# Instruction queues of tiles 1 to 3 laid out anew in a splat and wavelet-convolution kernel

**Profile.** One profiled execution on the slowest core, in us unless ns is written; L12 is line 12 of the kernel. 1 busy time (PEld: TensorE's weight loads), 2 busy tenths in 40 slices (PEclk: granted clock), 3 DMA queues, 4 the chain that ended last, 5 costly groups with the idle time before them and its releaser, 6 DMA issues.

```text
span 227.5 us, 3447 instructions
## 1 busy us (share of the span) xinstructions
PE 197.9 (87%) x1329; PEld 127.7 (56%) x1329; DVE 193.9 (85%) x243; ACT 118.7 (52%) x225; POOL 114.6 (50%) x79
## 2 busy tenths in 40 slices
PE   1005998999859999999989999999979999999991
PEld 1004886788647887878744455444534445544460
DVE  2986999999997974999999999599997999815764
ACT  2575996606747637604199864682248422732230
POOL 0498999700960027000008996727995999105000
PEclk9999999999997999999999999999999999999999
DMA  6999700000017072000000099999657694994475
GB/s 162 221 239 214 158 3 0 3 0 12 4 29 190 3 149 61 0 0 3 0 0 0 4 205 210 229 176 225 154 114 154 160 194 80 216 173 92 104 182 156
DMA packets 12036, 24.34 MB, mean 107 GB/s; under 512 B 5602, under 2 KB 6772, under 8 KB 10996
## 3 DMA queue, kind: packets, MB, share of 16 engines
q1 hardware_dynamic: 8756, 19.48, 39.2%
q10 hardware_dynamic: 3264, 4.65, 9.3%
HBM read 5.84 MB, written 4.72 MB: 46 GB/s over the span
## 4 chain that ended last, share of the span: by engine, by line
PE 49%; DVE 28%; POOL 9%; ACT 5%; DMA 4%; issue 2%; SPq 2%; DVEq 0%; ACTq 0%
PE psum L1051 23%; PE psum L979 21%; DVE psum L1235 18%; POOL kt L561 9%; DMA x_sb<-in_x_dram 4%; PE psum L942 3%; DVE x_sb L1140 2%; DVE xt_u L1256 2%; ACT cst L745 1%; SPq L437 1%; DVE x_sb L1299 1%; DVE small L1089 1%; ACT xt_u L781 1%; DVE hp L392 1%; DVE hp L391 1%
## 5 line engine op out<-in xcount | busy, mean ns | idle before, releaser
L1051 PE MATMUL psum<-xt_u,cv_t 128*128 128x480 f16 (+1 forms) x540 | 104.3, 356 | 2.6 <-ACT xt_u L781 2.6
L1051 PEld LDWEIGHTS psum<-xt_u,cv_t 128*128 128x128 f16 x540 | 52.6, 98 | 53.7 <-ACT xt_u L781 2.0
L979 PE MATMUL psum<-kt,xt_u 128*128 128x280 f16 (+14 forms) x648 | 75.8, 275 | 1.1 <-POOL kt L561 1.0
L979 PEld LDWEIGHTS psum<-kt,xt_u 128*128 128x128 f16 x648 | 59.3, 99 | 15.4 <-POOL kt L561 1.4
L1235 DVE SCALAR_TENSOR_TENSOR psum<-xh_t,dwc,psum 128x768 f32<-128x768 f32 (+1 forms) x36 | 64.8, 1820 | 3.3 <-ACT psum L770 2.6
L801 ACT ACTIVATE kt<-psum,small 128x10 f32<-128x10 f32 (+7 forms) x78 | 28.3, 450 | 34.3 <-PE psum L1051 34.3
L730 ACT ACTIVATE r_sb<-psum,small 128x480 f32<-128x480 f32 (+1 forms) x20 | 11.9, 638 | 24.0 <-PE psum L979 24.0
L1235 DVE SCALAR_TENSOR_TENSOR acc<-xh_t,dwc,acc 128x768 f32<-128x768 f32 (+1 forms) x12 | 21.7, 1836 | 3.1 <-ACT acc L770 2.9
L383 POOL TENSOR_TENSOR r_sb<-x_sb 128x1152 f32<-128x1152 f32 x2 | 5.3, 2642 | 30.7 <-DVE x_sb L1140 30.7
L942 PE MATMUL psum<-cst,xh_t 128*128 128x128 f32 x72 | 13.4, 314 | 5.9 <-DVE xt_u L1129 2.6
L609 POOL TENSOR_TENSOR hp<-kt 128x1152 f32<-128x1152 f32 x3 | 9.0, 3016 | 18.1 <-DMA kt<-kt 18.1
(11 more groups left out here) (136 smaller groups left out, 215.0 us busy)
## 6 DMA issues: line engine op xcount, KB each, us to landing
ht<-hp SPq DMA_DIRECT2D x16, 288.0 KB, 5.2
kt<-kt ACTq DMA_DIRECT2D x12, 288.0 KB, 5.3
r_sb<-x_sb SPq DMA_DIRECT2D x12, 288.0 KB, 7.6
out_dram<-r_sb SPq DMA_DIRECT2D x12, 288.0 KB, 4.0
x_sb<-in_x_dram SPq DMA_DIRECT2D x4, 576.0 KB, 13.7
x_sb<-in_x_dram SPq DMA_DIRECT2D x4, 288.0 KB, 5.4
x_sb<-in_x_dram SPq DMA_DIRECT2D x4, 192.0 KB, 7.5
cvw<-in_L_conv_cv_w_dram SPq DMA_DIRECT2D x1, 576.0 KB, 16.4
```

The source lines that it names most:

```text
L979: last = pe.matmul(o[:, lo - r0:hi - r0, c0:c1], xt[:, xs, t % 2, n, :], src[:, lo - ROWS[a][0]:hi - ROWS[a][0], :], start=(first and (xs, ...
L1051: last = pe.matmul(o[:, h0 - r0:h1 - r0, c0:c1], cv_t[:, ws, t, :], u[:, b % 2, us, h0 + dr:h1 + dr, c0 + dc:c1 + dc], start=(t == TAP_ORD ...
```

**Timings so far.**

| what | value |
|---|---|
| median of 3 runs | 229.89 us (229.80 to 229.92) |
| the profiled execution's own time | 229.32 us |
| its span in the trace | 227.5 us |
| TensorE matmuls busy | 197.9 us (87%) |
| VectorE busy | 193.9 us (85%) |
| ScalarE busy | 118.7 us (52%) |
| GpSimd busy | 114.6 us (50%) |
| chain that ended last | PE 49%, DVE 28%, POOL 9%, ACT 5%, DMA 4% |

**Task.**

```python
x = x + splat(gn(x), sigma_x, sigma_y, opacity)   # every pixel of a 48x48 patch spreads a 21x21 Gaussian, clip to 0..1
x = x + wavelet(gn(x), dw, pw, cv)                # Haar DWT, depthwise 3x3, pointwise, 3x3 conv, exact GELU, inverse DWT

# splat:   out = clip(einsum('bpc,phw->bchw', pixels * opacity, gaussians), 0, 1)
# wavelet: t = conv3x3(pointwise(depthwise3x3(dwt(x)))); x += idwt(gelu(t))
```

**Modification.** The same operations run on the same engines; the order in their queues differs. TensorE takes the turns at other places between the chunks (one table instead of two), the exchange and the moments one chunk later, and the weights two and three chunks later. VectorE computes the moments of pair 1 directly behind its statistics; the remainders of tile 2 stand ahead of and between the sums of tile 1, where they followed the first of them; the weights' scaling moves behind the remainders of tile 3, and the remainders of the weights behind the last taps. ScalarE normalises pair 1 and takes the turns of tile 2 before most clips of tile 1, the squares later, and the second image's subbands behind a clip of tile 3.

```diff
--- before.py
+++ after.py
@@ -298,11 +298,12 @@
             return [g for g, (r0, r1) in enumerate(SPLAT_GROUPS) if max(r0, w0) < min(r1, w1)]
 
 
-        FIRST_TURNS = {0: 3, 6: 4}
-        NEXT_TURNS = [{6: 0, 8: 1, 9: 2, 12: 3, 13: 4}, {12: 0, 13: 1, 14: 2, 16: 3, 17: 4},
-                      {3: 0, 4: 1, 5: 2, 7: 3, 8: 4}, {}]
-        TURN_WEIGHTS, FUSE_WEIGHTS = (3, 1), (3, 6)
-        EXCHANGE, MOMENTS, MOMENTS_IN = (1, 6), (2, 9), (0, 3)
+        TURNS_AFTER = {(0, 0): [(0, 3)], (0, 6): [(0, 4), (1, 0)], (0, 8): [(1, 1)], (0, 9): [(1, 2)],
+                       (0, 12): [(1, 3)], (0, 13): [(1, 4)],
+                       (1, 10): [(2, 0), (2, 1), (2, 2)], (1, 14): [(2, 3)], (2, 2): [(2, 4)],
+                       (2, 5): [(3, 0), (3, 1)], (2, 9): [(3, 2)], (2, 10): [(3, 3)], (2, 11): [(3, 4)]}
+        TURN_WEIGHTS, FUSE_WEIGHTS = (3, 3), (3, 9)
+        EXCHANGE, MOMENTS, MOMENTS_IN = (1, 7), (2, 10), (0, 3)
 
         HI_AFTER = {4: [(0, 2)], 5: [(0, 3)], 9: [(0, 4), (1, 0)], 13: [(1, 1)], 14: [(1, 2)],
                     16: [(1, 3)], 17: [(1, 4)]}
@@ -832,27 +833,31 @@
             clip_low(0, 1)
             for g in range(2, NG):
                 clip_low(0, g)
+            normalise(1, 0)
+            pixels_hi(2, 0)
+            normalise(1, 1)
+            pixels_hi(2, 1)
             clip_low(1, 0)
+            clip_low(1, 1)
+            pixels_hi(2, 2)
             squares(0, 0)
+            pixels_hi(2, 3)
+            clip_low(1, 2)
+            clip_low(1, 3)
+            clip_low(1, 4)
+            pixels_hi(2, 4)
             squares(0, 1)
-            clip_low(1, 1)
-            normalise(1, 0)
-            for m in range(TB):
-                pixels_hi(2, m)
-                if m == 1:
-                    normalise(1, 1)
             squares(1, 0)
-            for g in range(2, NG):
-                clip_low(1, g)
             pixels_hi(3, 0)
             squares(1, 1)
-            for m in range(1, TB):
-                pixels_hi(3, m)
+            pixels_hi(3, 1)
+            pixels_hi(3, 2)
             clip_low(2, 0)
+            pixels_hi(3, 3)
             clip_low(2, 1)
+            pixels_hi(3, 4)
             normalise_subbands(0)
             tap0(0)
-            normalise_subbands(1)
             for g in range(2, NG):
                 clip_low(2, g)
             act.wait_ge(wtr_done, len(W_BANKS))
@@ -860,13 +865,14 @@
                 act.activation(cv_mid[:, P * taps[0]:P * (taps[-1] + 1)], bank_tr[m][:, 0:len(taps) * P],
                                ACT.Copy).then_inc(mid_done, 1)
             clip_low(3, 0)
+            normalise_subbands(1)
+            clip_low(3, 1)
             for m, taps in enumerate(W_BANKS):
                 act.wait_ge(fused_done, m + 1)
                 if m == 0:
                     act.activation(edge_w[0:KE, :], bank_edge, ACT.Copy)
                 act.activation(cv_t[:, 0, taps[0]:taps[-1] + 1, :].rearrange("p t o -> p (t o)"),
                                bank_tr[m][:, 0:len(taps) * P], ACT.Copy).then_inc(w_hi_done, 1)
-            clip_low(3, 1)
             clip_low(3, 2)
             depth_hi(0)
             clip_low(3, 3)
@@ -1011,10 +1017,8 @@
             for t in range(TILES):
                 for n in range(CH):
                     splat(t, n)
-                    if t == 0 and n in FIRST_TURNS:
-                        turn(0, FIRST_TURNS[n])
-                    if n in NEXT_TURNS[t]:
-                        turn(t + 1, NEXT_TURNS[t][n])
+                    for tile, m in TURNS_AFTER.get((t, n), []):
+                        turn(tile, m)
                     if (t, n) == EXCHANGE:
                         exchange(1)
                     if (t, n) == MOMENTS:
@@ -1366,29 +1370,34 @@
             dve.wait_ge(x_in[2], 32 * PB)
             link(records(1, 0, 2 * SP, 0))
             pixel_stats(1, bn1)
+            pixel_moments(1)
             residual(0, 0)
             residual(0, 1)
             dve.wait_ge(x1_done, 2)
             row_sums(dve, 0).then_inc(rows_done, 1)
-            pixel_moments(1)
+            pixels_lo(2, [0, 1])
             pointwise_weights()
+            pixels_lo(2, [2])
             residual(1, 0)
+            pixels_lo(2, [3])
             sums(1, 0)
-            pixels_lo(2)
+            residual(1, 1)
+            sums(1, 1)
+            pixels_lo(2, [4])
+            pixels_lo(3, [0])
             full_scales()
-            residual(1, 1)
-            pixels_lo(3, range(1))
-            sums(1, 1)
-            pixels_lo(3, range(1, 3))
+            pixels_lo(3, [1, 2])
+            image_moments(0)
+            pixels_lo(3, [3])
+            residual(2, 0)
+            pixels_lo(3, [4])
             full_weights()
-            image_moments(0)
-            pixels_lo(3, range(3, TB))
-            residual(2, 0)
-            depthwise(0)
-            weights_lo()
+            depthwise(0, 1, 3)
             residual(2, 1)
+            depthwise(0, 3)
             for g in range(PARTS):
                 last_tap(0, g)
+            weights_lo()
             for g in range(PARTS):
                 depth_lo(0, g)
             gelu_bias()
```

**Forecast.** TensorE was taken to nearly set the pace, with VectorE close beside it, so both had to shorten. Taps 3 to 4 us earlier were to bring first quotient and tail some 3.3 us forward: 226.6 us, range 225.0 to 228.6.

**After the run.** Run time went up by 0.84%.

The changed kernel takes 231.83 us (median of 9 runs, 230.72 to 233.59) against 229.92 us for the kernel before in the same comparison (229.06 to 230.50): ratio 1.0084, interval 1.0058 to 1.0110. It is 1.9 us slower, where 3.3 us less had been forecast. The profiled execution took 232.06 us with a span of 230.3 us, 2.8 us above the span before. Of these, 0.6 us had accrued before the change acts: the statistics of pair 1 end at 50.90 us instead of 50.30.

The account below looks back on a forecast made before the run.

Parts of the forecast that it names:

- The 3.29 us of waits on TensorE will mostly go; the turns of tile 2 wait some 0.3 us: TensorE's 0.97 us wait for pair 1's pixels and 2.32 us for tile 2's remainder mostly vanish; new turn waits cost 0.3.
- The residual that now meets GpSimd is slower by under 1 us: On VectorE, the residual newly running beside GpSimd was to lose under 1 us.
- The slow clock goes with the stops: On TensorE, about 1.2 us of lower granted clock behind the second gap was to go with the 3.29 us.
- The moments wait some 0.7 us for the third turn of tile 3 to leave their bank: On TensorE, pair 0's moments need that turn out of their bank, a new wait of some 0.7 us.
- Apart, the column sums save 3.5 us: On VectorE, two column sums no longer beside GpSimd's were to save about 3.5 us.
- Earlier work fills the 2.94 us ahead of the taps: VectorE's 2.94 us before the taps were to be filled with work that had stood ahead of them.
- The early moments wait about 1.5 us for the exchange: The early moments, moved ahead of the residuals, were to wait about 1.5 us for the exchange.
- The rival that was named: Squares late on ScalarE hold back tile 3's turns and pair 0's moments; TensorE stalls 4 us or more; slower, chance 0.12.
- The weights' remainders behind the taps end near 111 us: Moved behind the taps, they were to end near 111 us, with the splat, so the first quotient comes some 3.3 us earlier.

**Why the prediction was wrong.**

The main cause of the slowdown is lost time on TensorE and VectorE together ahead of the moments of pair 0, which free the depthwise taps. TensorE's turns of tile 2 wait for pair 1's normalised pixels and stop 3.67 us; VectorE, whose queue now needs those turns early, is idle 13.28 us instead of 6.62 between the statistics of pair 1 and the taps, although its work there shrank by 4.26 us. The moments start at 84.66 us instead of 81.81, the taps at 91.91 instead of 88.94, and the last convolutions 2.67 us later. The changed kernel took 1.0084 times the time before. With the turns of tile 2 four chunks later alone it took 1.0126 times, with the weights' scales behind the moments alone 1.0246, and with both 1.0009 (0.9981 to 1.0038): each limit hid behind the other, and both edits together restore the time.

- "The 3.29 us of waits on TensorE will mostly go; the turns of tile 2 wait some 0.3 us." This step failed first. The moments of pair 1 were meant to free the normalisation earlier, and VectorE had them at 54.3 us instead of 56.7. But GpSimd's scale, bias and share of the pixels then ran beside VectorE's residuals and row sums and took 1.36, 1.06 and 3.45 us, so the pixels were ready at 60.6 us instead of 59.3, while TensorE, whose turns stand two chunks earlier, was there at 57.0 us instead of 58.4. With VectorE kept idle there the three operations took 0.58, 0.26 and 1.30 us and the stop vanished. The prediction had counted what VectorE and GpSimd lose side by side for the column sums and for a residual, but not for the normalisation that it moved to a new place. The Trainium skill says in "GPSIMD Engine Reference", section Specifications, that GpSimd's SBUF interfaces are shared with VectorE and that contention comes with VectorE instructions that have two SBUF inputs, among others. The trace agrees: residuals and row sums have two such inputs, and 3.45 us beside them stand against 1.30 without.
- "The residual that now meets GpSimd is slower by under 1 us." The loss was put on the wrong engine. VectorE's two residuals took 1.15 and 1.55 us there (1.09 and 1.55 before); GpSimd's three operations paid, 5.87 us instead of 2.14.
- "The slow clock goes with the stops." It came along with the new one: from 60.6 to 69 us the granted clock averaged 0.69 of full speed (levels 2.4 and 1.2 GHz), against 1.00 in the run with VectorE kept idle, which has no such stop. The same 51 matmuls, from the first turn of tile 2 to its fourth, took 8.20 us here (60.65 to 68.85) and 5.71 us there (56.74 to 62.45): the clock cost about 2.5 us.
- "The moments wait some 0.7 us for the third turn of tile 3 to leave their bank." The mechanism was right and far too small. In the changed kernel the stop at the turns hides this wait; with the turns of tile 2 four chunks later it was 3.16 us. The remainder that empties the bank stands behind the scales of the weights (3.1 us) in VectorE's queue. The two DMAs ahead of these scales added 0.53 us in that run. The prediction did not price the scales at their place in this queue.
- "Apart, the column sums save 3.5 us." Right: 0.66 and 0.65 us instead of 2.45 and 2.56. But the saving ended in waits. "Earlier work fills the 2.94 us ahead of the taps" failed: the wait is 2.87 us, since the taps still hang on the moments, which came 2.85 us later, and VectorE had finished the filling work before the taps were free.
- "The early moments wait about 1.5 us for the exchange." It was 2.11 us.
- The rival that was named gave 231.2 us, close to the measured 231.83, but through the squares late on ScalarE, so that its number is near is luck. With the squares of tile 0 put back ahead the ratio was 1.0093, and TensorE shows no wait between the stop and the moments in which it could have waited for squares. The stop and the slow clock that the rival described are real, from another source.
- "The weights' remainders behind the taps end near 111 us." They end at 117.16, since the taps start later, and TensorE waits 2.07 us for them; the splats had ended at 115.15 us. So part of the 2.67 us passes through them: the chain runs through VectorE there, with 2.60 us of quotients' remainders straight behind them. Their place was not tried alone. With both edits above they stay behind the taps, TensorE waits 0.90 us for them, and the time is that of the kernel before.

**What to carry to other kernels.**

When work is moved ahead in order to free a successor early, follow the successor's whole chain at its new place: which engine runs it, what runs beside it there, and which queue stands waiting for it in order. A queue that waits for an early result loses what stood in its place before, so shorter operations can lengthen a stretch; read busy and idle time of the stretch together. When an edit that surely removes a wait brings nothing, look for the second limit with almost the same time and remove both.

**What the runs showed of the hardware.**

Where VectorE and GpSimd met, these rows show one of them waiting for the other, and the one that started later paid. In the kernel before, GpSimd's share of the normalised pixels started ahead of a residual of VectorE:

```profile
57.92 1.35 POOL L541 TENSOR_SCALAR xh_t<-x_sb,small 128x1152 f32<-128x1152 f32 x1 [0.18 <-POOL small L534]
```

```profile
58.35 1.93 DVE L1140 SCALAR_TENSOR_TENSOR x_sb<-r_sb,x_sb 128x960 f32<-128x960 f32 x1
```

GpSimd kept its 1.35 us, and the residual took 1.93 us instead of 1.15 and ended 1.0 us behind GpSimd. In the changed kernel the same share started at 57.15 us, inside VectorE's row sums, which kept their 1.36 and 1.35 us and ended at 59.51; the share took 3.45 us and ended 1.1 us behind them. So in these rows the order of the starts says which engine is held up.

Very small GpSimd operations also stretch beside VectorE: one element to a partition took 1.36 and 1.06 us beside the residuals, 0.58 and 0.26 without. GpSimd's own column sums took 2.11 us in the changed kernel, where VectorE ran nothing of the kind, 2.50 before beside VectorE's.

The slow clock does not follow every stop. The 2.07 us ahead of the first convolution left the granted clock at 1.00 in the changed kernel (117.3 to 137 us). The same stop of 2.08 us was followed by 0.53 from 114.4 to 118 us in the run that kept VectorE idle beside GpSimd's normalisation and moved the pointwise weights into that time. Nine executions of the changed kernel spread over 2.87 us with mean clocks from 0.983 to 0.992.
